# Cross attention: half of each tile's probabilities turned in 32x32 squares by VectorE and moved by DMA and GpSimd

## The edit

Keys are laid out anew: the first 768 as 128 partitions by 6, the other 732 as 122 by 6. TensorE turns only the second part (6 pieces of 122 keys), and ScalarE alone copies them out of PSUM, in two copies of 384 columns. For the first part VectorE turns each tile's 128 x 768 within squares of 32 x 32, SBUF to SBUF (`block_turn`), so that 4 x 4 squares must still change places across partitions. Of the 16 moves of a group of tiles (tiles 0-3, tiles 4-6), 12 are DMAs of 32 partitions by 768 or 576 elements, issued by SyncE (`move`; the last six of a layer by ScalarE), and the 4 that stay in their partitions are copies by GpSimd (`own`). `values` has two units of columns (256 and 192) in place of three, and starts after the last tile of its group: its products with the moved squares come up to 5 tiles later. The inverses of sequence b are fetched after the first moves of sequence b + 1. Queries are kept in the order in which they are used, so that a sequence's load is two plain DMAs in place of six. The values have three buffers in layer 0, and the loads of keys and values are apart.

```diff
-KP, KJ = 125, 12
+KD, KP, KJ = 128, 122, 6
...
-                    last = eng_copy(qa[g * CW:(g + 1) * CW, :, o, i, :],
-                                    rows(q_ps[i % 2][o * CW:(o + 1) * CW, g, 0:HALF * S], g))
+                    last = eng_copy(qa[g * CW:(g + 1) * CW, :, :, o, :, i],
+                                    rows(q_ps[i % 2][o * CW:(o + 1) * CW, g, 0:HALF * S], g).rearrange("c b (t s) -> c b t s", s=8))
...
-    UNIT = (0, 0, 1, 1, 2, 2, 2)
-    COLS = ((0, 128), (128, 256), (256, 448))
-    PARTS = {1: (0, 0), 2: (0, 6), 3: (1, 0), 5: (1, 6), 6: (2, 0), 7: (2, 6)}
-    HJ = KJ // 2
-    ctx, kt, v = ahead.ctx, ahead.kt, ahead.v
-    kv_loaded = ahead.kv_loaded
-    R, C = 8 * 3 * KP, 2 * HALF * S
-    p = ahead.shared[:, 0:R].rearrange("q (a g k) -> q a g k", a=2, g=4)
-    cn = ahead.shared[:, R:R + C].rearrange("c (a n) -> c a n", a=2)
-    rrow = ahead.shared[:, R + C:R + 2 * C].rearrange("c (a n) -> c a n", a=2)
+    FIRST, COUNT = (0, 4), (4, 3)
+    W1, W2, JB = 3 * KD, 3 * KP, KJ * 32
+    PIECES = {5: (0, 0, 3), 6: (0, 3, 6), 7: (0, 6, 9), 8: (0, 9, 12), 9: (1, 0, 4), 10: (1, 4, 8), 11: (1, 8, 12)}
...
+        pt = space[0:KP, 0:KJ * C].rearrange("k (j o n) -> k j o n", j=KJ, o=2)
+        moved_to, blocks, at = [], [], KJ * C
+        for g, space_ in enumerate((m.normed[:, 0:4 * COUNT[0] * JB], st.sb(name + "blocks", [128, 4 * COUNT[1] * JB])[:])):
+            moved_to.append(space[:, at:at + 4 * COUNT[g] * JB].rearrange("k (q t j b) -> k q t j b", q=4, t=COUNT[g], j=KJ))
+            blocks.append(space_.rearrange("q (l t j b) -> q l t j b", l=4, t=COUNT[g], j=KJ))
+            at += 4 * COUNT[g] * JB
...
+        def part_at(g, l, qi):
+
+            return (moved_to[g][32 * l:32 * l + 32, qi].rearrange("k t j b -> k (t j b)"),
+                    blocks[g][32 * qi:32 * qi + 32, l].rearrange("q t j b -> q (t j b)"))
+
+        def move(eng, b, g, lanes):
+
+            eng.wait_ge(blocked, T * b + FIRST[g] + COUNT[g])
+            if b > 0:
+                eng.wait_ge(valued, 2 * (b - 1) + g + 1)
+            for l in lanes:
+                for qi in range(4):
+                    if qi != l:
+                        eng.dma_start(*part_at(g, l, qi)).then_inc(moved[g][b % 2], 16)
...
-                        lane = slice(to * CW, (to + 1) * CW)
-                        source = qa[half, b % HALF].rearrange("c o h s -> c o (h s)")
-                        for odd in range(2):
-                            sp.dma_start(q[lane, b % 2, 0:768].rearrange("c (i o n) -> c i o n", i=3, o=2)[:, :, odd],
-                                         source[:, odd, 0:384].rearrange("c (i n) -> c i n", i=3)).then_inc(q_loaded[b % 2], 16)
-                        sp.dma_start(q[lane, b % 2, 768:896].rearrange("c (o n) -> c o n", o=2),
-                                     source[:, :, 384:448]).then_inc(q_loaded[b % 2], 16)
+                        sp.dma_start(q[to * CW:(to + 1) * CW, b % 2],
+                                     qa[half, b % HALF].rearrange("c t o s h -> c (t o s h)")).then_inc(q_loaded[b % 2], 16)
...
-                        store_values(b + 1)
-                        if b + 2 < B:
-                            ahead.fetch_context(sp, b + 2)
-                        store_keys(b + 1)
+                    move(sp, b, 0, range(4))
+                    if b > 0:
+                        fetch_inverses(b - 1)
                     if b + 2 < B:
                         sp.wait_ge(scored, 2 * (T * b + 6) + 2)
                         fetch_queries(b + 2)
+                        if ctx is None:
+                            ahead.fetch_keys(sp, b + 2)
+                    if ctx is None and 0 < b < B - 1:
+                        sp.wait_ge(valued, 2 * b)
+                        ahead.fetch_values(sp, b + 1)
+                    if ctx is not None and b + 2 < B:
+                        store_values(b + 2)
+                    if ctx is not None and b + 3 < B:
+                        ahead.fetch_context(sp, b + 3)
+                    if ctx is not None and b + 1 < B:
+                        store_keys(b + 1)
+                    move(sp, b, 1, range(4) if b + 1 < B else range(2))
                     if b + 1 < B:
                         store_inverses(b)
-                    if ctx is None and b + 2 < B:
-                        sp.wait_ge(valued, 3 * b + 3)
-                        ahead.fetch_keys(sp, b + 2)
-                    if b + 1 < B:
-                        fetch_inverses(b)
...
+                def own(b, g):
+
+                    pool.wait_ge(blocked, T * b + FIRST[g] + COUNT[g])
+                    if b > 0:
+                        pool.wait_ge(valued, 2 * (b - 1) + g + 1)
+                    if ctx is not None:
+                        pool.wait_ge(roped, min(b + 3, B))
+                    if b - (g == 0) > 0:
+                        pool.wait_ge(scattered, b - (g == 0))
+                    for l in range(4):
+                        if l > 0 or g + b > 0:
+                            pool.wait_ge(kept_own, 4 * (2 * b + g) + l)
+                        pool.tensor_copy(*part_at(g, l, l)).then_inc(kept_own, 1)
...
+                    own(b, 0)
+                    if b > 0:
+                        scatter(b - 1)
+                    own(b, 1)
+                scatter(B - 1)
...
-                    for g in range(3):
+                    for g in range(2):
                         if n > 0:
-                            if g == 0:
-                                pe.wait_ge(pt_dve, n)
+                            pe.wait_ge(pt_kept, 2 * (n - 1) + g + 1)
+                        for k in range(3):
+                            j = 3 * g + k
+                            at = 2 * W1 + j % 2 * W2 + j // 2 * KP
+                            last = pe.transpose(T_ps[0:KP, g, k * 128:(k + 1) * 128], p[:, n % 2, at:at + KP], m.ident[:])
...
+                def values(b, g, first, end):
+
+                    a, z = columns(g)
+                    after = T * b + FIRST[g] + COUNT[g]
+                    if first == 0:
+                        if b > 0:
+                            pe.wait_ge(c_kept, 2 * (b - 1) + g + 1)
+                        pe.wait_ge(pt_kept, 2 * after)
+                        if ctx is None:
+                            pe.wait_ge(ahead.v_loaded[b % 2], 16 * (b // 2 + 1))
+                    for j in range(first, end):
+                        if j == KJ:
+                            pe.wait_ge(moved[g][b % 2], 192 * (b // 2 + 1))
+                            pe.wait_ge(kept_own, 8 * b + 4 * g + 4)
+                        for odd in range(2):
+                            out = C_ps[odd * CW:(odd + 1) * CW, g, 0:z - a]
+                            if j < KJ:
+                                last = pe.matmul(out, v[0:KP, b % nv, KJ + j, :], pt[:, j, odd, a:z], start=(j == 0), stop=False)
                             else:
+                                r, i = (j - KJ) // 3, (j - KJ) % 3
+                                last = pe.matmul(out, v[:, b % nv, 2 * i + r, :],
+                                                 moved_to[g][:, 2 * odd:2 * odd + 2, :, j - KJ, :].rearrange("k q t b -> k t q b"),
+                                                 start=False, stop=(j == 2 * KJ - 1))
...
-                    if k == 0 and b > 0:
-                        values(b - 1, *PARTS[7])
-                    elif k in PARTS:
-                        values(b, *PARTS[k])
+                    if k > 4:
+                        values(b, *PIECES[k])
+                    elif b > 0:
+                        values(b - 1, *PIECES[k + T])
                     if ctx is not None and k == 4 and b + 1 < B:
                         turn_keys(b + 1)
-                values(B - 1, *PARTS[7])
+                for k in range(T, T + 5):
+                    values(B - 1, *PIECES[k])
...
+                def block_turn(n):
+
+                    b, k = n // T, n % T
+                    g = group(k)
+                    dve.wait_ge(exp_ready, n + 1)
+                    if b > 0 and k == FIRST[g]:
+                        dve.wait_ge(moved[g][(b - 1) % 2], 192 * ((b - 1) // 2 + 1))
+                        dve.wait_ge(kept_own, 8 * (b - 1) + 4 * g + 4)
+                    dve.transpose(blocks[g][:, :, k - FIRST[g]].rearrange("q l j b -> q j l b"),
+                                  p[:, n % 2, 0:2 * W1].rearrange("q (j l b) -> q j l b", j=KJ, l=4)).then_inc(blocked, 1)
...
-                def keep(n):
-
-                    b, k = n // T, n % T
-                    dve.wait_ge(turned, 3 * n + 1)
-                    if b > 0:
-                        dve.wait_ge(valued, 3 * (b - 1) + UNIT[k] + 1)
-                    dve.tensor_copy(part_of(pt, 0, k), turned_part(0, k)).then_inc(pt_dve, 1)
...
                 negate(0)
                 negate(1)
                 for n in range(N):
-                    b, k = n // T, n % T
-                    if b + 1 == B and k == 3:
```

(138 more changed lines are left out.)

102 lines of the change are left out of this document (65 added, 37 removed).

## The program it belongs to

```python
q_hk = (hidden_q @ Wq.T).reshape(b, s, H, K)
q_big = jnp.einsum('bshk,hkq->bshq', q_hk, w_kc_q)
...
kv_rope = kv_c * cos[None] + _rotate_half(kv_c) * sin[None]
q_r = jnp.einsum('bshq,hqr->bhsr', q_big, W_qr)
k_r = jnp.einsum('bld,hdr->bhlr', kv_rope, W_kr)
scores = jnp.einsum('bhsr,bhlr->bhsl', q_r, k_r)
attn = jax.nn.softmax(scores, axis=-1)
ctx_c = jnp.einsum('bhsl,bld->bhsd', attn, kv_rope)
ctx_lat = jnp.einsum('bhsd,hkd->bshk', ctx_c, w_kc_kv)
out = ctx_lat.reshape(b, s, H * K) @ Wo.T
```

## The kernel as it stood

| what | value |
|---|---|
| profiled execution, its own time | 3438.26 us |
| its span in the profile | 3436.4 us |
| TensorE (PE) busy over the span | 3198.3 us, 93% |
| VectorE (DVE) / ScalarE (ACT) / GpSimd (POOL) busy | 50% / 40% / 14% |
| DMA engines' mean busy share, mean rate | 18.3% for the main queue, 49 GB/s |
| turning of layer 1: first and last start of L1631 | 1418.2 to 1904.8 us, 112 tiles |
| the same of layers 0 and 2 | 220.7 to 737.9 us; 2447.6 to 2934.1 us |
| VectorE per tile, layer 1: two passes L1696, copy of 512 columns L1713 | 940 and 998 ns; 688 ns |
| ScalarE per tile, layer 1: exponential L1740, two copies L1749 | 1546 ns; 583 ns each |
| GpSimd product over 128x448 from SBUF (L1354, in the making of the queries) | 1134 ns |
| inverses loaded from DRAM (30 issues in layer 1), issue to landing | 4.5 us |
| queries loaded for layer 2, issue to landing | 2.0 to 2.3 us |

### Its profile

How to read it: one execution, slowest core, us unless ns; L and a number is a source line. 1 busy time by engine, 2 the same in 40 slices (tenths; PEclk the granted TensorE clock), 3 DMA queues, 4 the chain that set the end, 5 groups by cost and what they waited for, 6 DMA issues and landing times. The chain is left out here.

```text
span 3436.4 us, 57125 instructions
## 1 busy us (share of the span) xinstructions
PE 3198.3 (93%) x22981; PEld 2108.8 (61%) x22981; DVE 1714.2 (50%) x3611; ACT 1381.9 (40%) x2348; POOL 489.0 (14%) x359
## 2 busy tenths in 40 slices
PE   4899999996999989999999999989899999768999
PEld 3667777774445553577777656753577777546444
DVE  6445555543232247666666233347666666464222
ACT  3346565541111132466666222222466666344221
POOL 4302122100216014200000000004200000102000
PEclk8899999997999989999999999999999999888999
DMA  1222332311222212112111110012122221100111
GB/s 30 81 64 55 58 63 49 62 42 54 87 74 89 87 30 79 32 42 51 50 50 38 47 34 24 24 41 77 32 45 48 52 47 38 33 11 22 32 38 36
DMA packets 195494, 167.41 MB, mean 49 GB/s; under 512 B 90260, under 2 KB 166022, under 8 KB 192784
## 3 DMA queue, kind: packets, MB, share of 16 engines
q1 hardware_dynamic: 195232, 163.76, 18.3%
HBM read 120.46 MB, written 21.23 MB: 41 GB/s over the span
## 5 line engine op out<-in xcount | busy, mean ns | idle before, releaser
L1740 ACT ACTIVATE l0x_shared<-l0x_shared,l0x_a_low 128x1500 f32<-128x1500 f32 x112 | 173.2, 1547 | 190.0 <-DVE l0x_shared L1696 189.9
L1740 ACT ACTIVATE l2x_shared<-l2x_shared,l2x_a_low 128x1500 f32<-128x1500 f32 x112 | 173.1, 1546 | 190.2 <-DVE l2x_shared L1696 188.0
L1740 ACT ACTIVATE l1x_shared<-l1x_shared,l1x_a_low 128x1500 f32<-128x1500 f32 x112 | 173.1, 1546 | 188.9 <-DVE l1x_shared L1696 188.9
L1631 PE MATMUL l0x_a_T_ps<-ident,l0x_shared 128*125 128x128 f32 x1344 | 177.3, 282 | 14.8 <-issue 14.7
L1631 PEld LDWEIGHTS l0x_a_T_ps<-ident,l0x_shared 128*125 128x125 f32 x1344 | 156.3, 188 | 39.3 <-issue 37.4
L1631 PE MATMUL l2x_a_T_ps<-ident,l2x_shared 128*125 128x128 f32 x1344 | 176.6, 281 | 0.8 <-ACT l2x_shared L1740 0.8
L1631 PE MATMUL l1x_a_T_ps<-ident,l1x_shared 128*125 128x128 f32 x1344 | 176.5, 281 | 0.8 <-ACT l1x_shared L1740 0.8
L1615 PE MATMUL l0x_a_S_ps<-l0x_kt,l0x_a_q 64*128 64x375 f32 x896 | 173.7, 506 | 2.8 <-DMA l0x_a_q<-l0x_qa 2.4
L1615 PE MATMUL l2x_a_S_ps<-l2x_kt,l2x_a_q 64*128 64x375 f32 x896 | 172.0, 501 | 2.2 <-DMA l2x_a_q<-l2x_qa 1.6
L1631 PEld LDWEIGHTS l2x_a_T_ps<-ident,l2x_shared 128*125 128x125 f32 x1344 | 155.1, 187 | 29.8 <-issue 28.2
L1631 PEld LDWEIGHTS l1x_a_T_ps<-ident,l1x_shared 128*125 128x125 f32 x1344 | 155.1, 187 | 29.8 <-issue 28.1
(11 more groups left out here) (657 smaller groups left out, 6016.1 us busy)
## 6 DMA issues: line engine op xcount, KB each, us to landing
l0f_gu<-in_L_ffn_gu SPq DMA_DIRECT2D x36, 256.0 KB, 2.6
l0x_a_q<-l0x_qa SPq DMA_DIRECT2D x64, 96.0 KB
l1x_a_q<-l1x_qa SPq DMA_DIRECT2D x64, 96.0 KB
l2a_w<-in_L_attn_qkv SPq DMA_DIRECT2D x16, 384.0 KB, 3.1
l2x_a_q<-l2x_qa SPq DMA_DIRECT2D x64, 96.0 KB, 2.3
l0x_raw<-in_ctx SPq DMA_DIRECT2D x16, 375.0 KB
kv_rotated<-l0x_v SPq DMA_DIRECT2D x16, 375.0 KB
kt_rotated<-l0x_kt SPq DMA_DIRECT2D x16, 375.0 KB
```

The lines of the kernel that those rows point to most:

```text
L1631: last = pe.transpose(T_ps[0:KP, g, kk * 128:(kk + 1) * 128], p[:, n % 2, j % HJ // 3 * 2 + j // HJ, j % 3 * KP:(j % 3 + 1) * KP], m.ident[:])
L1740: act.activation(p[:, n % 2], p[:, n % 2], ACT.Exp, bias=low[:, n % 2, 1:2], scale=-1.0, accum_out=den[:, b % 2, k:k + 1]).then_inc(exp_re ...
```

## Forecast, written ahead of the run

TensorE was taken as the bound. Removing 0.76 us from each of 336 tiles saves 255 us, less some 5 us a layer for tails and 15 us for start-up and stalls: stated as 3216 us, range 3180 to 3310.

## Timing with the edit

The edit saved 6.2% of the run time.

The changed kernel takes 3225.15 us (median; 3224.25 to 3235.55), the kernel before 3445.37 us in the same comparison: the ratio is 0.9375, with a 95% interval of 0.9353 to 0.9397. That is 220 us less; the prediction said 3216 us, with 3180 to 3310 as its range. The profiled executions have spans of 3436.4 and 3223.5 us, 212.9 us apart.

The account below looks back on a forecast made before the run.

Parts of the forecast that it names:

- the rest keeps pace: Other engines beside TensorE: expected to hold 3.63 us a tile, VectorE at about 3.1 us and ScalarE at about 2.7 us.
- TensorE sets the time where the change acts: Cross attention: TensorE busy 100.00 of 100 us at full granted clock, VectorE and ScalarE 62.
- the removed turns are worth 0.76 us a tile: TensorE's tile: six of twelve turns removed, all on the path, from 4.40 to about 3.63 us; 255 us over 336 tiles.
- values get a little cheaper: TensorE's value products, 1.43 us a tile before: same columns, a little less time in wider products, no separate size given.
- 5 us a layer for the ends: End of each layer: the last sequence's values wait for moves and run with nothing beside them, costing some 5 us.
- 15 us in all for start-up and stalls: Whole kernel: 15 us of the gain taken back for start-up and stalls.
- VectorE would have 3.1 us a tile: VectorE per tile: loses a 688 ns copy, gains a 768-column turn of 1.0 us; about 3.1 us with two passes.
- 1.7 + 2 x 0.45 us: ScalarE's work per tile after the change, stated as about 2.7 us.
- twelve moves cost SyncE 7.6 us: SyncE's queue: 12 x 0.64 us to issue, 2 to 4.5 us to land, wanted 14.5 us after the group's last turn.
- moves and loads fill about 20 of 25.4 us: SyncE's queue per sequence: two moves and the loads take about 20 of 25.4 us.
- layer 0 as the likeliest to stall: Layer 0, which has rotation and stores besides, was called the likeliest to stall; no separate size given.
- The slower side: Moves fail to keep up, issue or queue taking twice the time: about 33 us a sequence, 3,560 us; slower given 0.06.

## Review

### Why the prediction was right

The main cause of the 220 us is that TensorE, which sets the time of the cross attention, lost six of the twelve turns of every tile, and that what replaced them runs beside it. With six turns put back on TensorE, unused, and all else left as changed, the kernel took 3423.8 us, against 3225.2 us for the changed kernel and 3443.7 us for the kernel before, so that 199 of the 220 us went. In the other direction, the kernel before with six turns left out and its inverses fetched later, but without VectorE's turns, moves and wide products, took 3238.7 us.

The mechanism was right: the engine, the work taken off it, and that the rest keeps pace. That the time came within 9 us of the 3216 us stated is partly luck. A gain sized 20 us too high met a loss that was sized right only in its sum, and the prediction did not see that nearly all of the gain hangs on one part of the change, the later fetch of the inverses, without which the kernel takes 3413 us. The terms of the prediction add up to 3446 - 255 + 15 + 15 = 3221 us, not to 3216.

1. The prediction said that TensorE sets the time where the change acts. Right: it is busy 26.00 of 26.00 us of a sequence after the change too, and 30.82 of 30.82 before, both at the full granted clock.

2. It said that the removed turns are worth 0.76 us a tile, half of the 1.51 us that twelve take, and that values get a little cheaper. This term was sized too high. A tile went from 4.40 to 3.71 us, 0.69 us, or 232 us over 336 tiles where 255 were foretold. Six turns take 0.81 us and not 0.755, since a stretch of turns has a part that does not shrink with its number: with six unused turns added to the six, a stretch takes 1.46 us, 0.65 us more, and over the whole layer they cost 0.63 us a tile, so some 0.16 to 0.18 us of the 0.81 is fixed. Values went from 1.43 to 1.45 us a tile, up and not down; they now come in seven stretches a sequence where there were six, which would explain it but was not tried alone.

3. It took back 5 us a layer for the ends and 15 us in all for start-up and stalls. The ends were sized too low and the rest too high. From the last turn to the output projection the three layers took 11.1, 9.1 and 6.2 us longer than before, 26 us where 15 were put down. From the first to the last turn they took 81.1, 77.8 and 76.6 us less, 235 us in all, with no loss to start-up or stalls in it. Together that makes the 209.2 us by which the cross attention got shorter; the rest of the program took 3.7 us less. In layer 1 the end grew from 7.1 to 16.2 us: more of the last sequence's values run there with no turns or scores beside them, and TensorE waits 2.7 us for GpSimd's copies, which stand behind inverses that SyncE fetches only after the moves. TensorE is busy 5.70 of the last 10.60 us of this end, where it was busy 8.59 of 10.80 us before. The output projection then starts at a granted clock of 0.64, where it had 1.00 before:

```profile
1767.40:1775.40 8.00, 7.96 (x24) 6.56 (x25) 0.00 (x0) 1.49 (x2) 0.00 (x0) 0.64 0.88 325
```

```profile
1911.80:1919.80 8.00, 7.91 (x37) 7.01 (x38) 0.70 (x2) 1.49 (x2) 0.00 (x0) 1.00 0.88 327
```

   The first is after, the second before: 24 products in 8 us in place of 37.

4. It said that VectorE would have 3.1 us a tile, with 1.0 us for its turn. Right: 973 ns for 768 columns, with passes of 958 and 980 ns, and it is busy 20.23 us in seven tiles, 2.9 us each. For ScalarE it had 1.7 + 2 x 0.45 us, which is 2.6 and not the 2.7 it states, and no row has the 1.7: the exponential took 1.55 us before, and ScalarE is busy 17.18 us in seven tiles after, 2.5 us each. The Trainium skill, page "VectorE: DVE Perf Modes", section "The three transpose paths", says that this transpose only works within 32 x 32 blocks; the kernel's twelve moves and four copies a group are what that leaves to be done, and no run here tries a wider square.

5. It said that twelve moves cost SyncE 7.6 us and fit with a few microseconds over, and that moves and loads fill about 20 of 25.4 us. Right, and close: they took 8.8 and 7.6 us, and all issues 21.9 of 26.0 us. In layer 1 the last move of a first group is issued at 1464.5 us, the moves of the second group land 2.3 us after issue, and VectorE overwrites the first squares at 1469.6 us; if the first group's moves land as fast, some 2.8 us are over.

```profile
1469.58 0.97 DVE L1746 STREAM_TRANSPOSE normed<-l1x_shared 128x768 f32<-128x768 f32 x1
```

   With no moves after the first sequence of each layer the kernel took 3211.4 us, 14 us less, with the turns of layer 1 spanning the same 408.8 us: their traffic costs nothing in the middle.

6. It named layer 0 as the likeliest to stall. That step missed: layer 0 gained 70.0 us, as much as the others. What the runs show of the reason is in a part that the prediction had not priced, the later fetch of the inverses. In the kernel before with half the turns left out and nothing else, layer 0 stayed at 525.5 us, held by a loop of 34.1 us a sequence through store, fetch, product, rotation and keys; with the fetch later and the rotation ahead of the product it took 451.3 us. In the changed kernel itself, the fetch put back right behind its store makes SyncE wait some 10 us once a sequence for the store to land; the moves come late, and the kernel took 3413.0 us. There layer 0 lost 56 us and layers 1 and 2 lost 64 and 66 us, so in the changed kernel the late fetch is no matter of layer 0 alone, and that it is what keeps layer 0 from stalling is shown only in the kernel before. Alone, in the kernel before, the later order brought 10 us.

The slower side that the prediction described, moves that do not keep up, is thus real, but its cause is not the price of an issue: it is one wait in SyncE's queue ahead of the moves. The shares of the fetch position and of the plain query loads in keeping SyncE on time were not both measured; the query loads were not undone alone, nor was the third buffer of values in layer 0.

### What to carry to other kernels

Where one engine is busy without a gap, work taken off it is paid back at its marginal price: read the price of a stretch with its fixed part apart, and don't halve the whole. The engine queue that issues the transfers is then a resource of its own: sum its issues over a period and, above all, look for waits on landed transfers in it, since some 10 us of waiting there in each of 45 sequences cost 188 us here. A side change that looks worthless alone (10 us) can be what lets the main one pay (73 us, nearly all in one layer), so both must be tried together.

### What the runs showed of the hardware

- The store of the inverses, 7 x 128 elements of 4 bytes each going to places apart, took 10.9 us until SyncE could go on, in layer 1 of the changed kernel with the fetch put back right behind it. It took 14.5 us in layer 0 of the kernel before with half the turns left out. A move of 72 KB took 2.3 us. The Trainium skill, page "DMA: Bandwidth & Descriptors", section "Rules for kernel authors", says that a last dimension that is not contiguous lowers to one descriptor per element; the trace agrees, with 944 packets under 512 B around a store of 896 elements. Their number does not explain the time: the last of them was over 1.7 us after the issue, and in the 9.1 us from there until SyncE went on the DMA engines were all but idle. What the landing waited for in these 9.1 us stays open.

```profile
1549.50:1551.30 1.80, 1.80 (x14) 0.85 (x12) 1.19 (x3) 1.80 (x4) 1.08 (x2) 1.00 0.58 84
1551.30:1560.40 9.10, 9.10 (x76) 5.75 (x75) 6.20 (x14) 5.32 (x10) 2.21 (x3) 1.00 0.01 2
```

- GpSimd's product over 128 x 448 takes 1847 ns when its two operands are read in permuted order, as after the change, and 1137 ns before, when they aren't.
- TensorE, VectorE and GpSimd did the same work in 100 us at 137 and at 58 GB/s of transfers; the difference is moves between parts of SBUF.
- A TensorE wait of 5.2 us was followed by twelve products in 2.83 us in place of 1.52 us, at a granted clock of 0.50 (1.2 GHz). A late transfer can so cost more than its wait: with the fetch put back, TensorE waited 47.5 us for moves in layer 1, and its turns there spanned 60.1 us more. After a wait of 2.5 us in the same layer the twelve products still took 1.52 us, and the scores after the next turns 1.95 us in place of 1.53 us.
